# A vision transformer layer on one core: Q and K in three products of 128 features, with their copies and the weight splitting put elsewhere

**Profiler page.** One profiled execution on the slowest core, in us unless ns is written; L12 is line 12 of the kernel. 1 busy time (PEld: TensorE's weight loads), 2 busy tenths in 40 slices (PEclk: granted clock), 3 DMA queues, 4 the chain that ended last, 5 costly groups with the idle time before them and its releaser, 6 DMA issues.

```text
span 316.8 us, 8913 instructions
## 1 busy us (share of the span) xinstructions
PE 293.0 (92%) x3145; PEld 231.7 (73%) x3146; DVE 218.0 (69%) x569; ACT 142.7 (45%) x342; POOL 100.1 (32%) x165
## 2 busy tenths in 40 slices
PE   7997999999999999999999798797999999999674
PEld 2675989898989898989898676345666666666464
DVE  0347759797979797979797966685755565553454
ACT  1042355555555555555555442264544545443321
POOL 0325605454545454545454512160000000000231
PEclk9999999999999999999999799999999999999855
DMA  7795202020202020200000000000000000000034
GB/s 207 258 433 201 84 7 81 11 76 14 80 12 68 20 69 22 74 18 2 2 2 2 1 2 2 0 0 2 1 3 0 2 0 0 0 0 0 23 96 114
DMA packets 7346, 15.76 MB, mean 50 GB/s; under 512 B 2122, under 2 KB 5132, under 8 KB 7056
## 3 DMA queue, kind: packets, MB, share of 16 engines
q1 hardware_dynamic: 6346, 15.00, 14.2%
q10 hardware_dynamic: 966, 0.28, 0.4%
HBM read 13.46 MB, written 1.82 MB: 48 GB/s over the span
## 4 chain that ended last, share of the span: by engine, by line
PE 60%; DVE 13%; ACT 10%; issue 8%; DMA 3%; ACTq 2%; POOL 1%; DVEq 0%
PE work_ps L617 12%; PE turn_ps L842 7%; PE score_ps L828 6%; PE work_ps L828 6%; PE work_ps L633 5%; PE att_ps L842 5%; PE work_ps L710 4%; ACT k_x L471 4%; DMA causal_sb<-in_causal 3%; PE work_ps L654 3%; PE score_ps L606 2%; DVE xs L937 2%; DVE row_max L956 2%; PE att_ps L702 2%; PE work_ps L626 2%
## 5 line engine op out<-in xcount | busy, mean ns | idle before, releaser
L369 POOL TENSOR_TENSOR prob<-prob,inv_sum 128x444 f32<-128x444 f32 x32 | 29.8, 932 | 70.1 <-DVE inv_sum L973 70.1
L617 PE MATMUL work_ps<-early 128*111 128x192 f32 x264 | 46.7, 327 | 1.1 <-DMA early<-in_x 0.9
L617 PEld LDWEIGHTS work_ps<-early 128*111 128x111 f32 x264 | 41.9, 176 | 2.1 <-DMA early<-in_x 2.1
L476 ACT ACTIVATE prob<-prob 128x444 f32<-128x444 f32 x32 | 18.4, 574 | 52.4 <-DVE prob L961 52.4
L438 POOL TENSOR_TENSOR prob<-staged,one 128x74 f32<-128x74 f32 x21 | 6.1, 311 | 92.3 <-DVE staged L1141 81.8
L1129 DVE CAST early<-hid 128x333 f32 (+1 forms) x54 | 18.1, 335 | 23.4 <-ACT hid L570 23.2
L1131 DVE TENSOR_TENSOR early<-hid,early 128x333 f32 (+1 forms) x54 | 27.4, 507 | 7.5 <-DVE early L1129 2.1
L842 PE MATMUL turn_ps<-early,w2a_hl 128*128 128x333 f16 x162 | 31.9, 306 | 0.7 <-ACT staged L576 0.7
L654 PE MATMUL work_ps<-qkv_hl,xn_room 128*128 128x192 f16 x320 | 30.0, 246 | 0.2 <-DVE v_bd L946 0.2
L654 PEld LDWEIGHTS work_ps<-qkv_hl,xn_room 128*128 128x128 f16 x320 | 26.1, 98 | 1.5 <-DVE v_bd L946 0.4
L633 PE MATMUL work_ps<-xn_room,qkv_hl 128*128 128x222 f16 x220 | 26.5, 269 | 0.0
(11 more groups left out here) (130 smaller groups left out, 553.8 us busy)
## 6 DMA issues: line engine op xcount, KB each, us to landing
early<-in_x SPq DMA_DIRECT2D x10, 666.0 KB, 3.9
staged<-in_w SPq DMA_DIRECT2D x1, 2304.0 KB, 9.0
staged<-in_w SPq DMA_DIRECT2D x1, 1728.0 KB, 14.1
out<-h SPq DMA_DIRECT2D x10, 144.0 KB
early<-in_x SPq DMA_DIRECT2D x2, 333.0 KB, 6.8
early<-in_tok_w SPq DMA_DIRECT2D x2, 288.0 KB, 4.5
early<-in_w_in SPq DMA_DIRECT2D x1, 576.0 KB
out<-h SPq DMA_DIRECT2D x10, 22.5 KB
```

Source lines behind the costliest of these rows:

```text
L369: pool.tensor_tensor(pr, pr, inv_sum[i % 2][:].unsqueeze(2).broadcast_to([128, HEADS, TOK]), ALU.mult).then_inc(prob_ready, 1)
L617: mm = pe.matmul(work_ps[2][0:TT, t * DIM:(t + 1) * DIM], x_sb[n % 2][:, k, t * TT:(t + 1) * TT], tok_w_sb[:, k, :], start=(k == 0), stop= ...
```

**Old kernel.**

- median of three runs: 317.94 us (317.56 to 319.39)
- the profiled execution: 318.71 us, its span 316.8 us
- TensorE matmul (PE) / weight load (PEld) busy: 293.0 us (92%) / 231.7 us (73%)
- VectorE (DVE) busy: 218.0 us (69%)
- ScalarE (ACT) busy: 142.7 us (45%)
- GpSimd (POOL) busy: 100.1 us (32%)
- chain that ended last: PE 60%, DVE 13%, ACT 10%, issue 8%, DMA 3%

**Reference program.**

```python
h = tok(x)                                   # patches @ W + b, class token, positions: (64, 37, 192)
def attn(x):
    c = x @ (w_in + 8 * (B_in @ A_in)) + b_in
    q, k, v = heads(split(c, 3))             # 12 heads of 16
    w = softmax(causal(q @ k.T))
    return (w @ v) @ (w_out + 8 * (B_out @ A_out)) + b_out
h = h + attn(layernorm(h))
def ffn(x):                                  # one expert per image, by its mean token
    scores = softmax(mean(x, 1) @ Wg.T); e = argmax(scores)
    return scores[e] * (gelu(x @ W1[e] + b1[e]) @ W2[e] + b2[e])
out = h + ffn(layernorm(h))
```

**Change tried.** The two chunks of 96 features stay, but three products of 128 weight columns make Q and K together, instead of four. In the new order of the columns, `s0` is a whole first chunk, `two` and `one` are 64 and 32 features of a second chunk: product 0 makes Q's `s0` and `one`, product 1 the `two` of Q and of K, product 2 K's `s0` and `one`. `keys` runs products 2 and 1, `queries` product 0. ScalarE takes the chunks out of PSUM in these pieces (Q in three copies, K in six), and the counts of the waits follow. K's products move ahead of the second half of the next embedding, the K copies and the third exponential change places, VectorE makes the low halves before the second pair's sums, and the splitting of a share of weights into high and low halves moves into the next group (on ScalarE ahead of the first exponential). The arithmetic is the same.

```diff
--- before.py
+++ after.py
@@ -282,7 +282,10 @@
         FEATURES = ((0, slice(0, 128)), (DIM - 128, slice(256 - DIM, 128)))
         LOW_ROWS = (slice(0, 128), slice(0, DIM - 128))
 
-        K_FIRST, K_REST = (0,), (1,)
+        TWO, ONE, ALL = slice(0, 64), slice(64, HD), slice(0, HD)
+        Q_PIECES = ((TWO, 1, 0, 0, GT), (ALL, 0, 1, 0, 0), (ONE, 1, 1, HD, 0))
+        K_PIECES = ((ALL, 0, 0, 0, 0), (ONE, 1, 0, HD, 0), (TWO, 1, 0, 64, GT))
+        K_FIRST, K_REST = K_PIECES[:1], K_PIECES[1:]
 
         TURN2_BANK = [2] * (NG - 2) + [1, 0]
 
@@ -397,8 +400,8 @@
                     normalise(g, 2)
                 if g + 2 < NG:
                     inverse_std(g + 2, 0)
-                if 1 <= g <= W_GROUPS:
-                    split_low(g - 1)
+                if 2 <= g <= W_GROUPS + 1:
+                    split_low(g - 2)
 
             pool.memset(v_bd[:], 0.0).then_inc(zeroed, 1)
             pool.wait_ge(zeroed, ZEROED)
@@ -458,18 +461,20 @@
             def copy_q(n):
 
                 act.wait_ge(q_done, n + 1)
-                for c in range(2):
-                    act.activation(q_t[:, c, 0:GT], work_ps[1][0:HD, c * GT:(c + 1) * GT], ACT.Identity,
-                                   bias=q_bias_sb[:, c:c + 1], scale=1.0 / SPLIT).then_inc(q_copied, 1)
-
-            def copy_k(n, chunks):
+                for to, c, bank, at_row, col in Q_PIECES:
+                    rows = slice(at_row, at_row + to.stop - to.start)
+                    act.activation(q_t[to, c, 0:GT], work_ps[bank][rows, col:col + GT], ACT.Identity,
+                                   bias=q_bias_sb[to, c:c + 1], scale=1.0 / SPLIT).then_inc(q_copied, 1)
+
+            def copy_k(n, pieces):
 
                 act.wait_ge(k_done, n + 1)
-                for c in chunks:
-                    src = work_ps[0][0:HD, c * GT:(c + 1) * GT].rearrange("p (i k) -> p i k", k=TOK)
+                for to, c, bank, at_row, col in pieces:
+                    rows = slice(at_row, at_row + to.stop - to.start)
+                    src = work_ps[bank][rows, col:col + GT].rearrange("p (i k) -> p i k", k=TOK)
                     for b in range(2):
-                        act.activation(k_x[:, c, :, b, :], src, ACT.Identity, bias=k_bias_sb[:, c, b:b + 1],
-                                       scale=k_sel_sb[:, b:b + 1]).then_inc(k_copied, 1)
+                        act.activation(k_x[to, c, :, b, :], src, ACT.Identity, bias=k_bias_sb[to, c, b:b + 1],
+                                       scale=k_sel_sb[to, b:b + 1]).then_inc(k_copied, 1)
 
             def exps(g, p):
                 act.wait_ge(shift_done, nth(g, p) + 1)
@@ -513,6 +518,8 @@
                     copy_high2(g - 2)
                 if g > 0:
                     copy_prob(g - 1, PAIRS - 1)
+                if 2 <= g <= W_GROUPS + 1:
+                    split_high(g - 2)
                 exps(g, 0)
                 if g > 0:
                     copy_att(g - 1)
@@ -522,15 +529,14 @@
                 if g + 1 < NG:
                     copy_high(g + 1)
                 copy_prob(g, 0)
+                if g + 1 < NG:
+                    copy_k(g + 1, K_FIRST)
                 if pairs_of(g) > 2:
                     exps(g, 2)
-                if 1 <= g <= W_GROUPS:
-                    split_high(g - 1)
                 if g + 1 < NG:
-                    copy_k(g + 1, K_FIRST)
+                    copy_k(g + 1, K_REST)
                 copy_prob(g, 1)
                 if g + 1 < NG:
-                    copy_k(g + 1, K_REST)
                     copy_q(g + 1)
 
             for kc in range(2):
@@ -539,7 +545,7 @@
             copy_high(0)
             act.wait_ge(attn_loaded, 16 * ATTN_LOADS)
             act.wait_ge(zeroed, ZEROED)
-            copy_k(0, K_FIRST + K_REST)
+            copy_k(0, K_PIECES)
             copy_q(0)
             for g in range(NG):
                 group(g)
@@ -627,22 +633,22 @@
                                           xn[w][:, t, f0:f0 + 128], ident32_sb[0:TT, 0:TT])
                 mm.then_inc(xn_turned[w], 1)
 
-            def query_key(bank, first_col, done):
-                for c in range(2):
-                    for i, (wh, kc, slot) in enumerate(PARTS):
-                        mm = pe.matmul(work_ps[bank][:, c * GT:(c + 1) * GT],
-                                       qkv_hl[:, wh, kc, first_col + c * HD:first_col + c * HD + 128],
-                                       xn_t[:, slot, :, 0, :], start=(i == 0), stop=(i == len(PARTS) - 1))
-                mm.then_inc(done, 1)
+            def query_key(bank, col, chunk):
+                for i, (wh, kc, slot) in enumerate(PARTS):
+                    mm = pe.matmul(work_ps[bank][:, col:col + GT],
+                                   qkv_hl[:, wh, kc, chunk * 128:(chunk + 1) * 128],
+                                   xn_t[:, slot, :, 0, :], start=(i == 0), stop=(i == len(PARTS) - 1))
+                return mm
 
             def keys(n):
                 pe.wait_ge(xt_low[0], n * 2 + 2)
                 pe.wait_ge(xt_high[0], n + 1)
-                query_key(0, DIM, k_done)
+                query_key(0, 0, 2)
+                query_key(0, GT, 1).then_inc(k_done, 1)
 
             def queries(n):
 
-                query_key(1, 0, q_done)
+                query_key(1, 0, 0).then_inc(q_done, 1)
 
             def values(g, j):
 
@@ -657,8 +663,8 @@
                 mm.then_inc(v_done, 1)
 
             def scores(g):
-                pe.wait_ge(q_copied, 2 * g + 2)
-                pe.wait_ge(k_copied, 4 * g + 4)
+                pe.wait_ge(q_copied, 3 * g + 3)
+                pe.wait_ge(k_copied, 6 * g + 6)
                 if g > 0:
                     pe.wait_ge(shift_done, nth(g, 0))
                 pairs = pairs_of(g)
@@ -736,12 +742,12 @@
                     pe.wait_ge(*((h2_ready, g) if g > 0 else (h_ready, 2)))
                     embed(g + 2, 0)
                 turn_prob(g, 0)
+                if g + 1 < NG:
+                    pe.wait_ge(v_copied, nth(g, 2) + 1)
+                    keys(g + 1)
                 if g + 2 < NG:
                     embed(g + 2, 1)
                 weigh(g, 0)
-                if g + 1 < NG:
-                    pe.wait_ge(v_copied, nth(g, 2) + 1)
-                    keys(g + 1)
                 turn_prob(g, 1)
                 if g + 1 < NG:
                     queries(g + 1)
@@ -753,7 +759,7 @@
                     if g + 2 < NG:
                         pe.wait_ge(h_ready, g + 3)
                     elif g + 1 < NG:
-                        pe.wait_ge(q_copied, 2 * g + 4)
+                        pe.wait_ge(q_copied, 3 * g + 6)
                     else:
                         pe.wait_ge(v_copied, nth(g, 1) + 1)
                     turn(g - 1, 1, TURN2_BANK[g - 1])
@@ -991,10 +997,10 @@
                 if g > 0:
                     moments(g - 1, 1)
                 copy_v(g, 2)
+                low_halves(g + 1)
                 sums(g, 1)
                 if g > 0:
                     aggregate(g - 1, 1)
-                low_halves(g + 1)
                 shift(g, 2)
                 if g > 0:
                     norm(g - 1, 1)
@@ -1177,7 +1183,8 @@
     part = np.arange(HD)
     group, half, lane = part // 32, part % 32 // HDIM, part % HDIM
     spread = np.concatenate([(4 * group + 2 * c + half) * HDIM + lane for c in range(2)])
-    turned = np.concatenate([spread, DIM + spread, 2 * DIM + np.arange(DIM)])
+    s0, two, one = spread[:HD], spread[HD:HD + 64], spread[HD + 64:]
+    turned = np.concatenate([s0, one, two, DIM + two, DIM + s0, DIM + one, 2 * DIM + np.arange(DIM)])
     b_in = a["L0_attn_b_in"]
     b_k = b_in[DIM + spread].reshape(2, HD).T
     picks = half[:, None] == np.arange(2)[None, :]
```

**Effect.** The edit cost 0.99% of the run time.

The kernel after takes 322.12 us (median of 11 runs, 320.51 to 323.80) against 318.79 us of the kernel before (11 runs beside it). The ratio is 1.0099, with a 95% interval of 1.0075 to 1.0122: slower by one per cent, where 313.3 us had been forecast. The profiled execution took 323.8 us, its span is 322.0 us.

The account below looks back on a forecast made before the run. TensorE was taken to bound the groups' stage at 15.90 us a group, with a ScalarE chain nearly as long; 317.94 us less 5.0 (ten groups at 0.5) plus 0.4 at the start gave 313.3 us, range 311.3 to 316.2.

Parts of the forecast that it names:

- The saving of TensorE: In each group, Q and K take five fewer of their 20 products, which removes 0.55 us from TensorE's path.
- The second chain keeps pace: 0.5 us a group.: ScalarE's splitting and copies, VectorE, an exponential and the attention copy shorten along with TensorE; 0.5 us saved in ten groups each.
- The last Q copy ends 0.55 us earlier, just as TensorE does.: In a group, ScalarE's last Q copy ends about 0.55 us earlier than before, as TensorE's work does.
- The start: 0.4 us lost.: First group's copies stand alone behind its products, three longer, partly hidden behind an embedding half; 0.4 us back.
- The rival in the prediction: K's products wait for VectorE's low halves, copies lengthen ScalarE's run about 0.5 us a group: 323 us; slower had chance 0.07.
- a freed split of 1.37 us: ScalarE's weight split, 1.37 us, moves into its 2.45 us wait before the next group's first exponential.

**Why the prediction was wrong.**

The forecast was 313.3 us, by 0.5 us saved in each of ten groups and 0.4 us lost at the start. Measured were 322.12 us against 318.79 us before.

**The main cause.** The saving of TensorE was real, but two other limits each held it back, ScalarE's three more copies and a loop over VectorE and GpSimd; and the copies cost time at both ends of the attention stage besides. With six copies instead of nine the kernel took 317.69 us, a group 15.98. With nine copies, and GpSimd's spreading of the tokens moved behind its third normalisation, it took 321.55 us, a group 15.87. Only both together gave the products' half microsecond: 313.93 us, a group 15.51. That is nearly what was forecast, but for another kernel. So the copies are the greater part: 4.4 us (322.12 - 317.69) where the GpSimd order is as in the change, 7.6 us (321.55 - 313.93) where it is mended.

**"The second chain keeps pace: 0.5 us a group."** This step failed; a steady group went from 15.90 to 15.99 us. Two chains were counted, TensorE's and the one over ScalarE. A third was left out, a loop over VectorE, GpSimd and TensorE: from the copy of V through VectorE's queue to the sums of the third pair of images, that pair's normalisation on GpSimd, its turn, the scores and the next V. In the kernel before it had slack: the third pair's normalisation on GpSimd ended at 103.30 us, and TensorE turned it at 104.14. Making the low halves ahead of the second pair's sums puts the sums, and with them that pair's normalisation and the spreading of the tokens on GpSimd, 0.8 us later, onto VectorE's second layer normalisation. Its two instructions then took 2.37 us instead of 1.67. In the kernel before with this move alone they took 2.36 us and the group 15.99 us. With the spreading out of the way and six copies they took 1.12 us, and the group 15.51 us.

**"The last Q copy ends 0.55 us earlier, just as TensorE does."** The first half held roughly: counted from the scores of the group before, the last Q copy ended after 15.48 us instead of 15.85. But ScalarE's run was followed only to its end, and what failed stands in its middle. The copy of the second pair's probabilities comes behind all six K copies; the four behind the third exponential took 1.95 us, and the weighing, which everything later on TensorE stands behind, waited 0.37 us for it in every steady group. Taking that copy ahead of the last two K copies made it worse: a group of 16.41 us and 326.52 us, the scores now waiting for Q. With the other limit away, nine copies hold a group at 15.87 us.

**The start: 0.4 us lost.** The sign was right, the size was not: from the first product of K to the first scores it takes 5.59 us instead of 4.83, 0.76 us more. The first group then took 15.00 us instead of 15.66, which nearly made up for it. With six copies it takes 4.33 us to the first scores.

**The last group** was not in the sum. In the next-to-last group nothing is embedded, so TensorE has nothing to fill its waits with: it stood 1.43 and 1.16 us for GpSimd's normalised probabilities and 1.20 and 0.46 us for ScalarE's copies, within 9 us. Then the granted clock was 0.50 from 188 to 192 us, and twenty V products took 3.38 us instead of 1.82. The last group became 1.57 us longer. With filler products in three of those waits the clock stayed at 1.00, the group took 15.83 us as before, and the kernel 320.70 us.

**The rival in the prediction** (K's products wait for VectorE's low halves, 323 us) has nearly the measured time and the wrong mechanism: K's products waited for nothing, in the chain they follow the turn at once. The move of the low halves did the harm, but downstream of them. Its price was not worked out either: 1.3 us of copies less a freed split of 1.37 us leaves nothing, where it took 0.5 us a group.

**What was right:** K's products came 2.65 us earlier in a group (2.5 us forecast), the nine copies of a group took 4.14 us where the six had taken 2.70 (1.3 us more forecast), and the weight split went into ScalarE's wait (2.45 us became 1.19). The moves alone, with twenty products and six copies, left the kernel's time as it was: 318.49 us, ratio 0.9988 (0.9967 to 1.0009), although the move of the low halves cost each steady group 0.09 us.

What stays open: 1.07 us of the profiled executions' difference lies ahead of any changed work, in a stretch at half clock near 16 to 19 us that some executions have and others have not; it is not counted to the change. Another 1.4 us lies behind the last computation, where one of the last stores took 1.68 us to issue; the traces with nine copies have such a store there and those with six have not, and why is not shown.

**What to carry to other kernels.**

Where one engine is full, a saving there is worth only the distance to the next loop, and every loop has to be closed from a buffer's reuse back to itself, through the engines that look half idle; here a group took 15.51, 15.87 or 15.99 us, according to which limit was left. When an instruction is moved ahead of another in one queue, follow what the delayed one releases on other engines, and look at what it will then run beside. Narrower pieces cost the copying engine as much as whole ones here (0.52 to 0.53 us for 32, 64 or 96 rows), so fewer products bought with more copies is a bad trade where the copies stand between two products.

**What the runs showed of the hardware.**

A layer normalisation on VectorE (111x192, f32, SBUF to SBUF, per-partition scalars) stood still while GpSimd worked. Of the two instructions in the kernel after, the first took 2,081 ns and ended about when GpSimd's two instructions did (101.18 to 103.37 us); the second, behind them, took 367 ns. In three other runs the first took 1,381, 2,075 and 829 ns; in all four it ended 0.11 or 0.12 us after GpSimd's last instruction beside it. The kernel after, the kernel before, the one before with the low halves earlier, and the one with six copies and the spreading later (shortest, median and longest of the two, ns):

```profile
L924 DVE TENSOR_SCALAR xn<-h,mean_var,rstd x2: 367/1224/2081, 101.4 to 103.4; 111x192 f32<-111x192 f32 x2
L918 DVE TENSOR_SCALAR xn<-h,mean_var,rstd x2: 368/874/1381, 99.8 to 101.1; 111x192 f32<-111x192 f32 x2
L918 DVE TENSOR_SCALAR xn<-h,mean_var,rstd x2: 367/1221/2075, 100.7 to 102.7; 111x192 f32<-111x192 f32 x2
L924 DVE TENSOR_SCALAR xn<-h,mean_var,rstd x2: 368/598/829, 97.6 to 98.4; 111x192 f32<-111x192 f32 x2
```

The Trainium skill, page "SBUF — State Buffer", section "SBUF: two separate sides", says that VectorE in a two-port mode and GpSimd take a shared port pair as an exclusive lock for a whole instruction, and that the loser blocks fully. The trace agrees that the loser stands still: its 367 ns became 2,081, across two GpSimd instructions in a row. That this normalisation runs in such a mode no run shows.

A K copy on ScalarE took the same time with 32, 64 and 96 rows. From the lines by shape of the kernel after, 60 to 150 us (busy us, mean ns):

```profile
...
L476 ACT ACTIVATE k_x<-work_ps,k_bias_sb,k_sel_sb 96x222 f32<-96x222 f32 x12 | 5.8, 529 | 3.4 <-PE work_ps L638 3.4
L476 ACT ACTIVATE k_x<-work_ps,k_bias_sb,k_sel_sb 64x222 f32<-64x222 f32 x10 | 4.8, 533 | 0.1
L476 ACT ACTIVATE k_x<-work_ps,k_bias_sb,k_sel_sb 32x222 f32<-32x222 f32 x10 | 4.8, 524 | 0.1
...
```

The Trainium skill, page "ScalarE: Activation LUTs", section "Rules for kernel authors", budgets about 0.3 us an instruction and 0.83 ns an element; an estimate by that page for 222 elements is 0.48 us, and the K copies have 0.52 to 0.53 us for 32, 64 and 96 rows, the Q copies 0.43 to 0.44 us.

In the kernel after TensorE's granted clock fell to half (0.50) behind the four waits of 1.43, 1.16, 1.20 and 0.46 us. In the kernel before it was 0.50 from 180 to 182 us, behind waits of 1.43 and 0.51 us; with six copies it stayed at 1.00 behind waits of 1.43, 1.15, 0.19 and 0.79 us. So the lengths of the waits alone do not tell in which kernel it falls.
